# Gathered rows of the routed experts in two buffers, with transposes addressed by the parity of the step

## The diff under test

`tg` gets a second buffer and the gathers use them in turn, by the parity of the step. The gather of step r waits for the transposes of step r - 2 in place of r - 1, and also for the rows of step r - 1 to have landed. GpSimd's first two steps are written out, and its loop starts at step 2; it issues 60 steps' gathers here in place of 61. The transposes read at a first element that is computed from the step's parity in a register, except where the step is known when the program is written. `ysb` moves from `region1` to free space of `region2`; the other tiles keep their sizes.

```diff
--- before.py
+++ after.py
@@ -218,11 +218,10 @@
         kacc = carve(region1, D, parts=T)
 
         at[0] = 0
-        tg = carve(region1, 2 * 2 * D, F16).rearrange("p (c n) -> p c n", c=2)
+        tg = carve(region1, 2 * 2 * 2 * D, F16).rearrange("p (t c n) -> p t c n", t=2, c=2)
         tTc = carve(region1, 2 * KC * CH, F16).rearrange("p (s k n) -> p s k n", s=2, k=KC)
         gelc = carve(region1, 2 * CH).rearrange("p (c n) -> p c n", c=2)
         hTc = carve(region1, 2 * 2 * CH, F16).rearrange("p (s c n) -> p s c n", s=2, c=2)
-        ysb = carve(region1, 2 * D).rearrange("p (c n) -> p c n", c=2)
         b2bc = carve(region1, NE * D).rearrange("p (e n) -> p e n", e=NE)
 
         at[0] = 0
@@ -269,6 +268,7 @@
         x2_all = carve(region2, G * D).rearrange("p (j n) -> p j n", j=G)
         x2 = x2_all[0:T]
         mT = carve(region2, 2 * KC * GT, F16).rearrange("p (s k n) -> p s k n", s=2, k=KC)
+        ysb = carve(region2, 2 * D).rearrange("p (c n) -> p c n", c=2)
 
         at[0] = 0
         tTd = [carve(region2, 2 * KC * GT, F16).rearrange("p (s k n) -> p s k n", s=2, k=KC) for _ in range(2)]
@@ -658,12 +658,18 @@
 
             def rows_of(r, turn):
                 for c in range(2):
-                    rows_free = of(pool, 2 * r - 1 + c)
+                    if past(r):
+                        landed = of(pool, 32 * r)
+                    if past(r) and past(r - 1):
+                        rows_free = of(pool, 2 * r - 3 + c)
                     pool.wait_ge(sem["consts"], 1)
-                    if past(r):
+                    if past(r) and c == 0:
+                        pool.wait_ge(sem["g_in"], landed)
+                    pool.wait_ge(sem["consts"], 1)
+                    if past(r) and past(r - 1):
                         pool.wait_ge(sem["ct_ps"], rows_free)
                     pool.indirect_dma_start(
-                        out=tg[:, c, :], out_offset=None, in_=table2,
+                        out=tg[:, turn, c, :], out_offset=None, in_=table2,
                         in_offset=bass.IndirectOffsetOnAxis(ap=idx[:, 2 * turn + c:2 * turn + c + 1].bitcast(U32), axis=0),
                     ).then_inc(sem["g_in"], 16)
 
@@ -672,9 +678,12 @@
             pool.wait_ge(sem["ix_in"], 16)
             pool.nop().then_inc(sem["ix_taken"], 1)
             rows_of(0, 0)
-            with pool.Fori(1, (total + 1) // 2 + 1) as m:
-                for turn in (1, 0):
-                    r = 2 * m - turn
+            pool.wait_ge(sem["ix_in"], 32)
+            pool.nop().then_inc(sem["ix_taken"], 1)
+            rows_of(1, 1)
+            with pool.Fori(1, total // 2 + 1) as m:
+                for turn in (0, 1):
+                    r = 2 * m + turn
                     list_in = pool.to_reg((r + 1) * 16)
                     pool.wait_ge(sem["consts"], 1)
                     pool.wait_ge(sem["ix_in"], list_in)
@@ -683,7 +692,7 @@
             all_out = pool.to_reg(total * 16 + 16)
             pool.wait_ge(sem["consts"], 1)
             pool.wait_ge(sem["y_st"], all_out)
-            last_in = pool.to_reg((total + 1) // 2 * 64 + 32)
+            last_in = pool.to_reg(total // 2 * 64 + 64)
             pool.wait_ge(sem["consts"], 1)
             pool.wait_ge(sem["g_in"], last_in)
             pool.wait_ge(sem["x2_out"], 16 * NG)
@@ -1299,17 +1308,28 @@
 
             pe.wait_ge(sem["sched2_set"], 1)
 
+            tg_all = tg.rearrange("p t c n -> p (t c n)")
+
+            def rows_at(at, f):
+                first = at + f if isinstance(at, int) else nc.s_assert_within(
+                    at + f, 0, 8 * D - 128, skip_runtime_bounds_check_because="at is the first element of one of two buffers")
+                return tg_all[:, bass.ds(first, 128)]
+
             def turn_rows(r):
                 pe.wait_ge(sem["g_in"], (r + 1) * 32)
                 pe.nop().then_inc(sem["rows_landed"], 1)
                 if past(r):
                     pe.wait_ge(sem["ct_act"], r)
                     pe.wait_ge(sem["ct_dve"], r)
+                if isinstance(r, int):
+                    at = r % 2 * 4 * D
+                else:
+                    at = pe.snap((r & 1) * (4 * D), min_val=0, max_val=4 * D)
                 for c in range(2):
                     for part in range(2):
                         for k in range(KC):
-                            f = part * D + k * 128
-                            last = pe.transpose(parts16(2 + c, 128)[:, part, k, :], tg[:, c, f:f + 128], ident16[:, :])
+                            f = 2 * c * D + part * D + k * 128
+                            last = pe.transpose(parts16(2 + c, 128)[:, part, k, :], rows_at(at, f), ident16[:, :])
                     last.then_inc(sem["ct_ps"], 1)
 
             def hidden(e, r):
```

## The program it belongs to

```python
t = layernorm(x)
logits = t @ gate_w.T + gate_b
probs = softmax(logits)
top_v, top_i = top_k(probs, 2)
cw = zeros_like(probs).at[arange(T)[:, None], top_i].add(top_v)
hr = gelu(einsum('td,efd->etf', t, rw1) + rb1[:, None, :])      # routed, 8 experts
oe = einsum('etf,edf->etd', hr, rw2) + rb2[:, None, :]
routed = einsum('etd,te->td', oe, cw)
out = x + shared + routed
```

## Baseline

| | us |
|---|---|
| median of 3 runs | 2250.5 (2247.77 to 2253.26) |
| profiled execution, its time | 2250.51 |
| profiled execution, its span | 2248.9 |
| TensorE matmul busy, share of the span | 2042.3, 91% |
| VectorE busy | 1551.8, 69% |
| ScalarE busy | 1082.8, 48% |
| GpSimd busy | 1275.6, 57% |
| transposes of the routed stage, first and last start | 1557.1 to 1964.3 |

### One profiled run, no edit

The page is one execution under the profiler, slowest core; times in us unless marked ns, Lnnn a source line. Parts: engine busy times, 40 slices in busy tenths (PEclk is TensorE's granted clock), DMA queues, the critical chain, the costliest instruction groups (busy, mean ns, idle before and its releaser), DMA issues. The chain is left out here.

```text
span 2248.9 us, 46227 instructions
## 1 busy us (share of the span) xinstructions
PE 2042.3 (91%) x12932; PEld 1367.6 (61%) x12933; DVE 1551.8 (69%) x3789; ACT 1082.8 (48%) x2118; POOL 1275.6 (57%) x1370
## 2 busy tenths in 40 slices
PE   4898897899999999999999999983999999789998
PEld 2544454566666666666666666652666666557776
DVE  6888896577877788778877887874444444346666
ACT  3555664555646564656565556522343434223332
POOL 3665665777777777777777777711322222243433
PEclk9999999899999999999999999996999999899999
DMA  8637553788888888888888888852554545567775
GB/s 278 223 113 250 189 184 117 218 272 262 257 263 270 263 261 266 268 262 257 266 261 254 256 268 253 262 199 94 155 164 156 162 155 163 155 195 254 246 263 194
DMA packets 190000, 497.24 MB, mean 221 GB/s; under 512 B 42012, under 2 KB 54812, under 8 KB 188152
## 3 DMA queue, kind: packets, MB, share of 16 engines
q0 software_dynamic: 92720, 309.47, 46.4%
q1 hardware_dynamic: 66505, 135.52, 17.3%
q10 hardware_dynamic: 30719, 51.60, 6.1%
HBM read 373.91 MB, written 122.50 MB: 221 GB/s over the span
## 5 line engine op out<-in xcount | busy, mean ns | idle before, releaser
L665 POOL DMA_INDIRECT region<-table,idx x122 | 116.5, 955 | 356.2 <-PE bank L1312 268.8
L625 POOL DMA_INDIRECT region<-table,ebuf x225 | 225.5, 1002 | 82.6 <-issue 81.7
L625 POOL DMA_INDIRECT Wff<-table,ebuf x225 | 218.4, 971 | 74.0 <-issue 73.4
L334 PE MATMUL bank<-Wff,region 128*125 128x512 f16 (+1 forms) x636 | 245.1, 385 | 13.1 <-DVE region L2061 8.0
L335 PE MATMUL bank<-Wff,region 128*125 128x512 f16 (+1 forms) x636 | 244.1, 384 | 0.0
L336 PE MATMUL bank<-Wff,region 128*125 128x512 f16 (+1 forms) x636 | 244.0, 384 | 0.0
L632 POOL DMA_INDIRECT Wff<-table,ebuf x200 | 196.6, 983 | 61.0 <-issue 60.4
L632 POOL DMA_INDIRECT region<-table,ebuf x200 | 193.8, 969 | 61.0 <-issue 61.0
L1149 PE MATMUL bank<-region,ohs 128*125 128x512 f16 x850 | 192.4, 384 | 10.5 <-DMA region<-table,ebuf 10.4
L1149 PE MATMUL bank<-Wff 128*125 128x512 f16 x850 | 188.3, 380 | 0.0
L2026 DVE COPY region<-bank 128x1024 f16<-128x1024 f16 x60 | 41.5, 692 | 178.4 <-PE bank L1312 178.4
(11 more groups left out here) (327 smaller groups left out, 5504.5 us busy)
## 6 DMA issues: line engine op xcount, KB each, us to landing
yd<-region ACTq DMA_DIRECT2D x59, 512.0 KB, 3.1
x2d<-region SPq DMA_DIRECT2D x25, 512.0 KB
table<-region SPq DMA_DIRECT2D x25, 512.0 KB, 4.6
region<-x2d SPq DMA_DIRECT2D x25, 512.0 KB, 5.1
table<-region POOLq DMA_DIRECT2D x50, 250.0 KB, 3.4
xnt<-region POOLq DMA_DIRECT2D x25, 500.0 KB, 4.0
region<-xnt SPq DMA_DIRECT2D x25, 500.0 KB, 5.4
x2t<-region SPq DMA_DIRECT2D x25, 500.0 KB
```

The costliest lines, as they stand in the source:

```text
L334: wmm(ps, xh, wh, start=first, stop=False)
L625: pool.indirect_dma_start(out=ring[j][:, s, :], out_offset=None, in_=table, in_offset=bass.IndirectOffsetOnAxis(ap=ebuf[j][:, 2 * s:2 * s ...
L665: pool.indirect_dma_start(out=tg[:, c, :], out_offset=None, in_=table2, in_offset=bass.IndirectOffsetOnAxis(ap=idx[:, 2 * turn + c:2 * tur ...
```

## Forecast, written ahead of the run

The prediction took TensorE to bound the routed stage. It added 47 us of address work and subtracted 28 us of removed waits, +19 us, for 2269 us, range 2220 to 2322 us.

## Measured

The kernel now needs 1.2% less time.

The changed kernel takes 2223.65 us (median of 4 runs, 2222.69 to 2224.8) against 2250.72 us of the kernel before in the same comparison: a ratio of 0.988, with a 95% interval of 0.9863 to 0.9897. It is faster by 27 us, and slower had been forecast.

What follows compares the result with a forecast made beforehand.

Steps and rivals of the forecast that it cites:

- a cost of 47 us: Routed stage, TensorE's queue: computing the transposes' addresses from a register adds 0.8 us a step, 47 us over 59 steps.
- a gain of 28 us: Routed stage: gathers starting almost a step (6.5 us) earlier remove about 28 us of TensorE's waits for rows.
- That TensorE bounds the stage: Routed stage, about 1552 to 1964 us, 59 steps: TensorE hardly rests between two steps of a quiet stretch.
- nearly all waits for rows but the first would go: Routed stage: of 43.5 us of TensorE waits in 27 places, nearly all but the first 15.4 us go.
- one or two for each transpose, must come between them: TensorE's queue: one or two register operations per transpose must come between weight loads and matmuls that run back to back.
- The price of 50 ns for each transpose: TensorE's queue: estimated extra time for each of 16 transposes a step, beside 65 ns for load and matmul together.
- Some hides while earlier matmuls still run: Routed stage: part of the 47 us of address work is hidden behind earlier matmuls; no size given.
- The forecast's own opposite case: TensorE's queue runs far enough ahead, or register operations are cheap: 28 us kept nearly whole, 2224 us; faster given 0.37.
- The moved output buffer, no effect: Routed stage: the buffer of the longer-lived outputs moves without a new wait.

## Looking back

### Why the prediction was wrong

The forecast was 2269 us and slower, the sum of a cost of 47 us and a gain of 28 us; the kernel takes 2223.65 us against 2250.72 us and is faster. The step that failed is the cost: computing the transposes' addresses from a register, set at 50 ns for each transpose and 47 us in all, costs about 6 us or less in the changed kernel, since it runs while the array still has earlier matmuls to do. With the transposes reading a constant tile at a fixed address and all waits kept (the routed part of the output is then meaningless) the kernel took 2217.2 us.

- **That TensorE bounds the stage: right. That nearly all waits for rows but the first would go: in part.** The steps were mostly 6.36 to 6.60 us apart in quiet stretches and are 6.10 us apart now. TensorE's waits for rows fell from 43.5 us in 27 places to 24.6 us in 4. The first, 15.5 us, is the start of the stage; three others, 9.1 us together, stayed. Of the 28 us that had been expected to go, 18.9 us went.
- **The gain of the two buffers, 28 us: near, and in part by luck.** The kernel with fixed addresses is 33 us below the 2250.5 us before. Fewer waits went than expected, but a wait costs more than its idle time. A matmul's row lasts 0.27 us where the next one starts 0.11 us later, so 0.16 us of each gap stand in no wait, and small gaps are not shown as waits at all. Steps of the kernel before that have no wait in the trace were mostly 6.36 to 6.41 us long, and not 6.10. In the step that ends at 1658.31 us, the whole difference is one gap, 0.40 us from start to start in place of 0.11 (start, length and instruction in the kernel before):

```profile
1657.80 0.27 PE L1324 MATMUL bank<-region,Wff 128*128 128x256 f16 x1
1657.91 0.27 PE L1325 MATMUL bank<-region,Wff 128*128 128x256 f16 x1
1658.31 1.05 PE L1312 MATMUL bank<-ident,region 128*128 128x128 f16 x16
```

- **Register operations, "one or two for each transpose, must come between them": one does, but beside the array and not in its way.** The trace has one fused operation of 46 ns for each transpose, in TensorE's sequencer, the part that takes the instructions ahead of the array. In a quiet step this sequencer is 1.4 us ahead when the group begins and 0.4 us ahead when it ends. The group takes 1.06 us as before, and the step is 6.10 us with and without addresses.
- **The price of 50 ns for each transpose: too low where it is paid, and nearly nowhere paid.** Behind a wait, at full clock, a transpose takes 133 ns in place of 56, 77 ns more. (The 65 ns of the prediction were 1.05 us over 16, which counts the last one's whole row; they start 56 ns apart.) Where the wait is long and the granted clock has fallen to 0.50, a group takes 2.19 us with addresses (at 1912.89 us) and 1.87 us without, so only 0.3 us are the addresses. With the addresses kept and the gathers put back to waiting for the step before, the kernel took 2289.97 us, 39.5 us more than before. That this is near the 47 us of the forecast is luck: 77 ns each would be 72 us over 58 steps, and a part was hidden even there. What failed is the sum: the cost and the gain were added as if they were independent. The same wait that the change removes is what would have exposed the cost.
- **"Some hides while earlier matmuls still run": it is nearly all that hides.** The forecast's own opposite case, a queue that runs far enough ahead, is the mechanism that acted, and it had been given the smaller chance without a row for or against it. That its 2224 us are so near the measured time is luck in part: the gain was 33 us and not 28, and the cost about 6 us and not nothing.
- **The margin is narrow.** With one more sequencer instruction ahead of each transpose the kernel took 2345.71 us, 122 us more: the lead of about 1.7 us was used up in nearly every step, and a step took 8.19 us.
- **The moved output buffer, no effect: right.** Moved alone, the kernel took 2249.98 us, a ratio of 0.9996 (0.9987 to 1.0005).

The Trainium skill, on the page "TensorE: Matmul & The Clock Gate" (section "Architectural detail: the array is 16× 32×32, not 1× 128×128"), gives TensorE's queue 64 entries and says that weight loads can be pulled ahead of matmuls in flight. The trace agrees that the sequencer runs ahead of the array: by an estimate from its rows, the 1.4 us of lead over matmuls 0.109 us apart are 13 pairs of load and matmul, 26 instructions. No run here shows 64.

### What to carry to other kernels

In these runs, work of TensorE's sequencer (addresses from registers, no-operations) was free as long as the array's work queued ahead of it was longer, and was paid behind a wait: 1.2 us for 16 transposes at full clock, 0.3 us where the clock had already fallen. So take the wait away first, and price the address work in the schedule that results. A removed wait gives back more than its idle row, since a matmul's row is longer than the distance to the next. When a stage runs at the pace of its array, look at the transfers of the next stage: issued a few microseconds early, they can slow the last ones that this stage still needs.

### What the runs showed of the hardware beyond that

- A no-operation that raises a semaphore has a row of 51 ns on TensorE's sequencer, but made each transpose's share of the sequencer's time some 150 ns longer (127 to 280 ns); the register operation has a row of 46 ns and cost 77 ns where it was exposed. The row of a sequencer instruction is less than its price.
- A wait of 3.7 us costs more than itself. In the chain of waits of the changed kernel, the matmuls behind the wait for the last rows follow each other 0.43 us apart, against 0.21 us in a quiet stretch. The granted clock was 0.50 there (1939 to 1941 us), which is 1.2 GHz in place of 2.4. The step behind the wait at 1912.89 us was 8.80 us long and not 6.10; in the kernel before, without address work, the step behind the wait of 5.26 us was 8.90 us long.

```profile
1940.11 0.43 PE bank L334
1940.54 0.43 PE bank L335
1940.97 0.43 PE bank L336
```

- A stretch of slowed transposes can bring the lower clock too. Behind a wait of 1.73 us the group with addresses took 2.28 us at full clock, and the granted clock was 0.50 right behind it (1577 to 1580 us). In the kernel before, a wait of 2.56 us and a group of 1.05 us in the same place left it at 1.00.

- GpSimd paused once for about 5 us between the two gathers of a step, without anything in the trace that it waited for, and in both kernels ahead of its 114th gather of the stage: at 1930.92 us before and at 1907.93 us after. What it did there was not found out.

```profile
1930.92 0.95 POOL L665 DMA_INDIRECT region<-table,idx  x1 [4.92 <-issue]
```

```profile
1907.93 0.97 POOL L671 DMA_INDIRECT region<-table,idx  x1 [4.98 <-issue]
```

- Lists with 143 to 256 empty places of 256, which all name one row, made steps 0.9 to 1.2 us longer in the kernel before; with different rows there it took 2239.83 us in place of 2249.03 us.
